# Attention in eight units: a loop over images, against units written out with constant waits

## The diff under test

The loops over the four images on SyncE, TensorE, ScalarE and VectorE become written-out code, so that the waits' values are constants. The last block of each unit is copied out in the first step of the next unit, always, and inverted there too; only the very last is done at the end. The steps in which VectorE inverts change from the fourth step of each block (steps 3, 7, 15, 27, ... of the unit) to steps 5, 11, 15, 27, .... On SyncE's queue the division of block i moves ahead of the load of the next unit's queries i; it stood behind it. Some waits on a semaphore that was long set, beside register-valued ones, go.

```diff
-INVERT_STEP = 3
+INVERT_STEPS = [STEPS[1] + 1, STEPS[2] - 1] + [STEPS[i] + 3 for i in range(2, QBLOCKS)]
...
-                scaled_due = worked_out(sp, n + 1)
-                sp.wait_ge(ones_loaded, ONES_COUNT)
-                sp.wait_ge(scaled, scaled_due)
+                sp.wait_ge(scaled, n + 1)
...
-            with sp.Fori(0, IMAGES) as b:
-                nc.cur_bb.disable_value_cache()
+            for b in range(IMAGES):
                 for r in range(GROUPS):
                     u, after, other = b * GROUPS + r, (b + 1) % IMAGES if r else b, 1 - r
                     for i in range(QBLOCKS):
                         n = block_of(u, i)
-                        if i:
-                            divide(b, r, i - 1, block_of(u, i - 1))
-                        kv_due, summed_due = worked_out(sp, (n + KV_FIRST) * KV_COUNT), worked_out(sp, step(u, STEPS[i]))
-                        sp.wait_ge(ones_loaded, ONES_COUNT)
-                        sp.wait_ge(kv_loaded, kv_due)
-                        sp.wait_ge(summed, summed_due)
+                        sp.wait_ge(kv_loaded, (n + KV_FIRST) * KV_COUNT)
+                        at_least(sp, summed, step(u, STEPS[i]))
                         load_kv(after, other, i, i + 1)
                         for x in range(STEPS[i], STEPS[i + 1]):
                             for k, j in turned_in(x):
                                 move_maxima(target(u, k), j)
-                        q_loaded_due, summed_due = worked_out(sp, (n + QBLOCKS) * Q_COUNT), worked_out(sp, step(u, STEPS[i + 1]))
-                        sp.wait_ge(ones_loaded, ONES_COUNT)
-                        sp.wait_ge(q_loaded, q_loaded_due)
-                        sp.wait_ge(summed, summed_due)
+                        divide(b, r, i, n)
+                        sp.wait_ge(q_loaded, (n + QBLOCKS) * Q_COUNT)
+                        sp.wait_ge(summed, step(u, STEPS[i + 1]))
                         load_q(after, other, i)
-                    divide(b, r, QBLOCKS - 1, block_of(u, QBLOCKS - 1))
...
-                pe.wait_ge(ones_loaded, ONES_COUNT)
...
-            with pe.Fori(0, IMAGES) as b:
-                nc.cur_bb.disable_value_cache()
+            for b in range(IMAGES):
...
-            with act.Fori(0, IMAGES) as b:
-                nc.cur_bb.disable_value_cache()
+            for b in range(IMAGES):
...
-                        elif y == 0 and r:
-                            copy_out(u - 1, 0, QBLOCKS - 1)
+                        elif y == 0 and u:
+                            copy_out(u - 1, 1 - r, QBLOCKS - 1)
...
-                    if r:
-                        copy_out(u, r, QBLOCKS - 1)
+            copy_out(UNITS - 1, GROUPS - 1, QBLOCKS - 1)
...
-            with dve.Fori(0, IMAGES) as b:
-                nc.cur_bb.disable_value_cache()
+            for b in range(IMAGES):
...
-                        if y == INVERT_STEP and (i or r):
-                            invert(block_of(u, i) - 1)
+                        if x in INVERT_STEPS and (u or x != INVERT_STEPS[0]):
+                            invert(block_of(u, INVERT_STEPS.index(x)) - 1)
...
-                    if r:
-                        invert(block_of(u, QBLOCKS - 1))
+            invert(UNITS * QBLOCKS - 1)
```

More of the change, by code:

```diff
@@ L1494, in weigh @@
                 act.wait_ge(scored, step(u, x) * 2 + (p + 1))
-                if p == 0 and (r or x > 1):
+                if p == 0 and (u or x > 1):
                     act.wait_ge(summed, step(u, x) - 1)
                 elif p == 0 and x == 0:
-                    act.wait_ge(summed, step(u, 0))
+                    at_least(act, summed, step(u, 0))
                 place = (PLACE_OF["s", x or STEPS[QBLOCKS], p]) % RING_A
@@ L1505, in copy_out @@
                 act.wait_ge(summed, step(u, STEPS[i + 1]))
-                act.wait_ge(scaled, block_of(u, i) - (1 if r or i else 0))
+                at_least(act, scaled, block_of(u, i) - 1)
                 nc.scalar.activation(o_sb[:, i % 2, :], ps_o[:, :], ACT.Copy).then_inc(o_copied, 1)
@@ L1577, in invert @@
                 dve.wait_ge(sums_loaded, n * 16 + 16)
-                dve.wait_ge(rows_stored, n * 32)
+                at_least(dve, rows_stored, n * 32)
                 nc.vector.reciprocal(share[:, :], sums[:, :]).then_inc(inverted, 1)
```

## The program it belongs to

```python
qkv = x @ w_attn
q, k, v = jnp.split(qkv, 3, axis=-1)
...
att = jnp.einsum('bqhd,bkhd->bhqk', q, k) * scale
...
att = jnp.where(causal[None, None, :, :], att, -jnp.inf)
att = jax.nn.softmax(att, axis=-1)
out = jnp.einsum('bhqk,bkhd->bqhd', att, v).reshape(Bt, Tt, Ct)
return out @ w_proj
```

## Where the time went without the edit

| | |
|---|---|
| median of 3 runs (lowest to highest) | 8666.65 us (8665.13 to 8688.66) |
| the profiled execution, its span | 8668.27 us, 8666.2 us |
| instructions | 143878 |
| span busy: TensorE, VectorE, ScalarE, GpSimd | 79%, 82%, 59%, 42% |
| of 400 us in attention (6000 to 6400): TensorE, VectorE, ScalarE | 354.31, 334.42, 307.59 us |
| VectorE's waits for sums before the 64 reciprocals | 83.1 us in 13 waits |

### Its profile

How to read it: one execution, slowest core, us unless ns; L and a number is a source line. 1 busy time by engine, 2 the same in 40 slices (tenths; PEclk the granted TensorE clock), 3 DMA queues, 4 the chain that set the end, 5 groups by cost and what they waited for, 6 DMA issues and landing times. The chain is left out here.

```text
span 8666.2 us, 143878 instructions
## 1 busy us (share of the span) xinstructions
PE 6823.5 (79%) x41584; PEld 2536.8 (29%) x41584; DVE 7066.6 (82%) x6838; ACT 5093.4 (59%) x7567; POOL 3680.1 (42%) x1881
## 2 busy tenths in 40 slices
PE   7977777777777777777655488989898988989777
PEld 2322222222222222222222122222222222222344
DVE  2129999999999999999855587878787877878688
ACT  2335555555555555555544277777777777777522
POOL 0018888888888888988800000000000000000166
PEclk9989999999999999999977699999999999999999
DMA  3234444444444444444555410100101010100122
GB/s 103 74 137 161 168 168 168 162 164 169 168 167 159 167 169 167 166 161 167 186 166 181 135 32 21 30 28 24 30 24 31 19 36 17 33 26 27 37 68 68
DMA packets 405260, 906.67 MB, mean 105 GB/s; under 512 B 71866, under 2 KB 173114, under 8 KB 404554
## 3 DMA queue, kind: packets, MB, share of 16 engines
q1 hardware_dynamic: 404828, 900.88, 31.0%
HBM read 747.68 MB, written 152.99 MB: 104 GB/s over the span
## 5 line engine op out<-in xcount | busy, mean ns | idle before, releaser
L1555 DVE TENSOR_REDUCE at_top<-at_ring 128x2 f32<-128x1024 f32 (+2 forms) x2384 | 2609.4, 1129 | 448.0 <-PE at_ring L1374 233.8
L1500 ACT ACTIVATE at_weights<-at_ring,d 128x1024 f32<-128x1024 f32 (+3 forms) x2304 | 2341.7, 1041 | 731.6 <-PE at_ring L1397 455.7
L733 POOL TENSOR_TENSOR ss_drive<-ss_b_sb,ss_dx 128x1024 f32<-128x1024 f32 x1028 | 2409.7, 2356 | 406.8 <-DVE ss_h L827 361.8
L827 DVE TENSOR_TENSOR_SCAN ss_h<-ss_ps_decay,ss_carry,ss_drive 128x1024 f32<-128x1024 f32 x1025 | 2403.9, 2345 | 64.8 <-POOL ss_drive L733 60.1
L654 ACT ACTIVATE ss_ps_decay<-ss_delta,d 128x512 f32 (+1 forms) x2053 | 1399.5, 682 | 1376.7 <-DVE ss_h L827 1376.7
L539 PE MATMUL ss_ps_y<-ss_hc,c 128*128 128x512 f32 x4104 | 1993.0, 606 | 137.1 <-POOL ss_bc L782 137.1
L1548 POOL TENSOR_TENSOR at_o_out<-at_o_sb,at_inverse 128x512 f32<-128x512 f32 x64 | 81.3, 1271 | 3746.4 <-DMA at_inverse<-shares 3746.4
L1446 PE MATMUL at_ps_o<-at_weights,at_v_sb 128*32 128x256 f32 (+2 forms) x16896 | 1388.2, 401 | 14.1 <-ACT at_weights L1500 12.5
L836 DVE TENSOR_TENSOR ss_hc<-ss_h,ss_ps_c 128x1024 f32<-128x1024 f32 x1025 | 1252.2, 1222 | 86.8 <-PE ss_ps_c L529 48.9
L529 PE MATMUL ss_ps_c<-ss_bc,c 96*128 (+1 forms) x2052 | 636.2, 392 | 782.2 <-DVE ss_hc L836 761.6
L1384 PE MATMUL at_ring<-at_k_sb,at_q_sb 48*128 48x512 f16 (+3 forms) x4768 | 912.2, 381 | 274.6 <-ACT at_weights L1500 151.8
(11 more groups left out here) (195 smaller groups left out, 6218.2 us busy)
## 6 DMA issues: line engine op xcount, KB each, us to landing
ss_b_sb<-b_rows SPq DMA_DIRECT2D x1032, 512.0 KB, 3.7
cb_y<-scan_out SPq DMA_DIRECT2D x20, 2048.0 KB, 10.8
ss_x_in<-scan_in SPq DMA_DIRECT2D x66, 512.0 KB, 5.6
scan_in<-cf_dir SPq DMA_DIRECT2D x16, 2048.0 KB, 6.9
scan_out<-ss_y_sb SPq DMA_DIRECT2D x64, 512.0 KB, 5.7
ex_att<-attended SPq DMA_DIRECT2D x68, 256.0 KB, 2.8
at_v_sb<-values SPq DMA_DIRECT2D x65, 256.0 KB, 2.7
values<-cb_v_sb SPq DMA_DIRECT2D x64, 256.0 KB, 2.2
```

Of the source, the lines that this page charges most:

```text
L733: nc.gpsimd.tensor_tensor(drive[:, n % RING, :], b_sb[:, n % RING, :], dx[:, ds(half(q), STEP)], ALU.mult).then_inc(driven, 1)
L827: nc.vector.tensor_tensor_scan(h[:, n % 2, :], decay_of(n), drive[:, n % RING, :], initial=carry[:, ds(((q % SCAN_CHUNKS + SCAN_CHUNKS - 1 ...
L1500: nc.scalar.activation(weights[:, x % 2, p, :, off:BANK], ring[place][:, :].rearrange("p (e q) -> p e q", q=BANK)[:, :, off:BANK], ACT.Exp ...
L1555: nc.vector.reduce_max(top[:, :, p, t, kk], ring[slot][:, :].rearrange("p (e q) -> p e q", q=BANK)[:, :, 0:width], AX.X).then_inc(maxed, 1)
```

## On the chip

Faster: a run takes 1.2% less time than it did.

| | before | after |
|---|---|---|
| median, lowest to highest | 8666.38 us, 8665.13 to 8688.66 (4 runs) | 8562.77 us, 8561.77 to 8576.74 (4 runs) |
| ratio, 95% interval | | 0.9878, 0.9859 to 0.9897 |
| the profiled execution, its span | 8668.27 us, 8666.2 us | 8561.77 us, 8559.8 us |
| instructions | 143878 | 130326 |
| VectorE's waits for sums before the 64 reciprocals | 83.1 us in 13 | 76.9 us in 16 |

The account below looks back on a forecast made before the run. The prediction took TensorE, ScalarE and VectorE to turn around one ring of three score buffers. Savings of 32 + 24 - 10 = 46 us plus about 8 us gave 8666.65 - 54 = about 8612 us, 8 times in 10 between 8572 and 8640.

Parts of the forecast that it names:

- constants in place of registers: Plain steps on all engines: constant wait values change nothing, as neither profile row shows time lost to working out values.
- the sum of the block ends: Image ends and second units' block 0: 32 + 24 - 10 = 46 us saved, plus about 8 us.
- 32 us at the image ends: End of each of the first three images: TensorE's gaps behind ScalarE and VectorE go, 3 x 10.6 us.
- 24 us at block 0: Inversion of block 0 in the four second units: four TensorE gaps of 6.04 us go.
- 10 us given back: Block 0's later inversion: about 1.4 us of wait stays, now in seven units instead of four.
- 8 us more for loop edges: Loop edges and later refilling of the ring of three score buffers: about 8 us more saved.
- the wait that stays: Block 0's inversion, seven units: 6.6 + 5.2 - 10.4 = about 1.4 us of wait each.
- The forecast's way to the other side: SyncE's queue delays block 0's sums: VectorE stalls some 10 us in all eight units, 8690 us; chance of slower 0.04.

## Afterwards

### Why the prediction failed

The main cause of the measured 104 us is a wait on ScalarE in the plain steps, which the prediction gave nothing. It was foretold that constants in place of registers would change nothing there, because the two rows it went by showed no time lost to working out a value. The time was in the trace of the kernel before, under another name: ScalarE's idle time ahead of a step's first exponential, 0.46 us, is put down there to the score product. From that product's start to the exponential's start the kernel took 0.53 us; written out it takes 0.44 us. The wait for the scores comes true last, but the program asked for it first and then worked out the value for a second, older wait. So the late wait sat on a register operation, and the exponential came behind it. ScalarE, TensorE and the ring form a closed loop, so what one link gains shortens every such step: 2.59 us became 2.49 us. The same loop still sets the pace there: in a step VectorE stands idle for 0.13 us between two pairs of reductions, and ScalarE for 0.25 us behind the score product.

Only swapping those two waits, with loops and register values kept, took the kernel from 8666.83 to 8588.05 us: 79 us, three quarters of the gain. Putting one register operation back between the waits of the written-out kernel cost 58 us. Writing out TensorE alone, which had more register operations than any other engine, gave 15 us and left the step at 2.59 us.

The Trainium skill, in "Perfetto Trace Analysis", section "Per-instruction lifecycle: what the profiler-reported window actually captures", says that a sequencer-only instruction waits for its semaphores in the sequencer, which decodes the next one only after it, while an instruction of ScalarE or VectorE is pushed into a wait queue and leaves the sequencer free. The traces agree: 0.53 us with the wait on a register operation, 0.43 us with the same wait on the exponential itself.

The second failed step is the sum of the block ends: 32 us at the image ends and 24 us at block 0 saved, 10 us given back, 8 us more for loop edges. The gaps at the image ends did close; VectorE's wait at block 0 of the second unit only shrank, from 6.58 to 4.29 us. Written out with constants in the old schedule the kernel takes 8537.98 us; with the moved block ends it takes 8562.77 us. They cost about 25 us, where some 54 us were foretold as gain; the two were measured on different chips, and the span of attention in the two traces differs the same way, 2991.8 against 3021.5 us. So the direction of the forecast came true through the term that it had put at nothing: that was luck. The term that failed is the wait that stays: "about 1.4 us" in seven units. VectorE's waits for sums are 76.9 us after and 83.1 us before; over eight units that is 9.6 us each. The forecast followed one division, block 0's, and counted the steps up to it. In fact the divisions of the last block, block 0 and block 1 hang on one queue, each held by a reciprocal at a fixed step, and in the traces of the second unit a link from one reciprocal to the next takes 17.5 to 19.4 us where the second one waits. A reciprocal that is due sooner than that comes late. The last block's sums were asked for at 5371.35 us and inverted only at 5384.04 us, at step 5; block 0's came 19.0 us later, where the six steps to step 11 left about 15 us (six times 2.49): 4.29 us late. Block 1's reciprocal is due only 4 steps (10 us) behind and came late again, by 5.74 us; the forecast had no term for it. The forecast's way to the other side named that queue, and it priced it at 10 us a unit, which is what came; the gain elsewhere covered it.

Moving the last block's inversion two steps earlier, so that eight steps lie ahead of block 0's, freed block 0 of all its waits, but left up to 8.65 us at block 1: 8549.54 us. Putting the queries' loads back ahead of the division gave 8562.11 us, no difference: between two divisions the queue issues the same kinds of loads in either order. By an estimate from these spacings (eight steps take 19.7 us there, a link up to 19.4 us) three reciprocals eight steps apart would hardly wait; no run tried it.

What stays open: of the 129 us that constants gave in the old schedule (8666.83 to 8537.98), 79 are the swapped waits, if the gains add up, and 50 lie elsewhere. Part of that is the loops' turn at each image's end, where from the last block's copy to the next copy the kernel before took 5797.63 - 5774.69 = 22.9 us and the written-out one in the old schedule 5757.90 - 5742.52 = 15.4 us; three such turns make 22 us. The rest was not separated. With the earlier inversion VectorE waits less in all, 59.2 us, than in the old schedule with constants, 64.0 us, and yet the kernel took 8549.54 against 8537.98 us, on another chip: whether these waits are all that the new schedule costs is not shown.

### What to carry to other kernels

Where two waits stand ahead of one instruction and one value is worked out at run time, ask for the wait that comes true early first and for the late one last, so that it sits on the instruction itself; look at the instruction listing for a register operation that carries the late wait. In a closed loop of engines price every hand-over by start-to-start times, since idle time "behind TensorE" can hold an instruction that the profile does not count, and an engine whose rows name no pause need not be the one that sets the pace. Before moving a stage that hangs on one serial queue, measure one link, from one fixed point to the next, and compare it with the time between the fixed points, for all the links behind the first too.

### What the hardware showed that was not expected

- A register operation that holds the late wait, ahead of an ACTIVATE, cost 0.09 us at each hand-over: 0.53 against 0.44 us from product to exponential.
- A wait whose value comes from a register, but which sits on the ACTIVATE itself, showed no cost: 0.43 us with the swapped waits, in the loop.
- At the loop's turn after the first image ScalarE stood 3.78 us and VectorE 2.90 us without any wait that the trace names; written out without the loops, in the old schedule, ScalarE's next exponential followed the copy at once (5743.02 after 5742.52 us). The Trainium skill, "Runtime: NRT & Kernel Launch", section "Instruction fetch mechanics", says that a taken branch to a target outside the fetched pages stalls the engine for an instruction fetch; the two gaps are in keeping with that, and no run isolated it.
